# A graph layer's search for misplaced edges: four parts through PSUM in place of one pass in SBUF

## The diff under test

The search is cut into four parts of 404 columns, after turns 1 and 3 of block 0 and turns 1 and 2 of block 1. Each part copies its destinations into columns of the PSUM bank `ps_I` that were unused, and runs the four passes of the old search there: every pass reads or writes that PSUM area. Each part leaves one column of maxima, and the last part takes their maximum. The comparison of `settle_at` with `base_all` stays where it was (`find_early`). TensorE's transpose moves from the end of block 0 to the end of block 1, `set_flags` from turn 0 of block 1 to turn 0 of block 2, and TensorE's wait for the flags into `raw_turn`, which runs once in every block from block 2 on.

```diff
+    FAR = NTILE // 4
+        far_part = sb("far_part", [P, 4])
...
-            def find_far():
+            def find_far(part):
+                lo, n = part * FAR, FAR
+                work = ps_I[:, WIN:WIN + n]
+                tall = work.rearrange("p (k t) -> p k t", t=4)
+                part_base = base_f[:, lo // 4:(lo + n) // 4].unsqueeze(2).to_broadcast([P, n // 4, 4])
                 dve.wait_ge(idx_cast, 3)
-                relative(NCUT, NTILE)
-                far = dst_i[:].bitcast(F32)
-                dve.wait_ge(rel_ready, 2)
-                nc.vector.tensor_scalar(far, rel[:], 0.0, float(WIN - 1), ALU.max, ALU.min).then_inc(far_ready, 1)
-                dve.wait_ge(far_ready, 1)
-                nc.vector.tensor_tensor(far, far, rel[:], ALU.not_equal).then_inc(far_ready, 1)
-                dve.wait_ge(far_ready, 2)
-                nc.vector.scalar_tensor_tensor(out=far, in0=dst_f[:], scalar=1.0, in1=far, op0=ALU.add, op1=ALU.mult
-                                               ).then_inc(far_ready, 1)
-                dve.wait_ge(far_ready, 3)
-                nc.vector.tensor_reduce(farmax[:], far, AX.X, ALU.max).then_inc(farmax_ready, 1)
-
+                if part:
+                    dve.wait_ge(far_parts, part)
+                nc.vector.tensor_copy(work, dst_f[:, lo:lo + n]).then_inc(far_ready, 1)
+                dve.wait_ge(far_ready, 5 * part + 1)
+                nc.vector.tensor_tensor(rel[:, lo:lo + n].rearrange("p (k t) -> p k t", t=4), tall, part_base, ALU.subtract
+                                        ).then_inc(far_ready, 1)
+                dve.wait_ge(far_ready, 5 * part + 2)
+                nc.vector.tensor_scalar(work, rel[:, lo:lo + n], 0.0, float(WIN - 1), ALU.max, ALU.min).then_inc(far_ready, 1)
+                dve.wait_ge(far_ready, 5 * part + 3)
+                nc.vector.tensor_tensor(work, work, rel[:, lo:lo + n], ALU.not_equal).then_inc(far_ready, 1)
+                dve.wait_ge(far_ready, 5 * part + 4)
+                nc.vector.scalar_tensor_tensor(out=work, in0=dst_f[:, lo:lo + n], scalar=1.0, in1=work,
+                                               op0=ALU.add, op1=ALU.mult).then_inc(far_ready, 1)
+                dve.wait_ge(far_ready, 5 * part + 5)
+                nc.vector.tensor_reduce(far_part[:, part:part + 1], work, AX.X, ALU.max).then_inc(far_parts, 1)
+                if part == 3:
+                    dve.wait_ge(far_parts, 4)
+                    nc.vector.tensor_reduce(farmax[:], far_part[:], AX.X, ALU.max).then_inc(farmax_ready, 1)
+
+            def find_early():
...
+                    if isinstance(b, int) and (b, c) in ((0, 1), (0, 3), (1, 1), (1, 2)):
+                        find_far(((0, 1), (0, 3), (1, 1), (1, 2)).index((b, c)))
                     if isinstance(b, int) and (b, c) == (0, 2):
-                        find_far()
-                    if isinstance(b, int) and (b, c) == (1, 0):
+                        find_early()
+                    if isinstance(b, int) and (b, c) == (2, 0):
                         set_flags()
...
+                    pe.wait_ge(flag_ready, 1)
...
-                    if isinstance(b, int) and (b, c) == (0, 3):
+                    if isinstance(b, int) and (b, c) == (1, 3):
                         pe.wait_ge(farmax_ready, 1)
-                        pe.wait_ge(raw_ready, 2)
+                        pe.wait_ge(raw_ready, 4)
                         nc.tensor.transpose(ps_B[0:1, 0:P], farmax[:], ident[:]).then_inc(farT_ready, 1)
-                    if isinstance(b, int) and (b, c) == (1, 0):
-                        pe.wait_ge(flag_ready, 1)
```

More of the change, by code:

```diff
@@ L144, in gnn_program @@
         far_ready = sem("far_ready")
+        far_parts = sem("far_parts")
         eps_set = sem("eps_set")
```

## The computation

```python
h = jnp.maximum(_layernorm(x, axis=-1), 0.0)
node_t = h @ W_node + b_node
edge_t = edge_features @ W_edge + b_edge
messages = node_t[src] * edge_t
aggregated = jax.ops.segment_sum(messages, dst, num_segments=6250)
return x + aggregated @ W_out + b_out
```

## Baseline

| | us |
|---|---|
| median of the runs | 1978.96 (1978.64 to 1985.59) |
| profiled execution | 1977.4, span 1975.6 |
| GpSimd busy | 1482.7 (75%), of it the row gathers 1425.8 (1504 gathers, 948 ns each) |
| TensorE busy | 1740.5 (88%) |
| VectorE busy | 950.9 (48%) |
| ScalarE busy | 587.6 (30%) |

### Its profile

One profiled execution on the slowest core, in us unless ns is written; L12 is line 12 of the kernel. 1 busy time (PEld: TensorE's weight loads), 2 busy tenths in 40 slices (PEclk: granted clock), 3 DMA queues, 4 the chain that ended last, 5 costly groups with the idle time before them and its releaser, 6 DMA issues.

```text
span 1975.6 us, 49110 instructions
## 1 busy us (share of the span) xinstructions
PE 1740.5 (88%) x10495; PEld 1549.1 (78%) x10495; DVE 950.9 (48%) x2123; ACT 587.6 (30%) x1035; POOL 1482.7 (75%) x1571
## 2 busy tenths in 40 slices
PE   8879888899889888898898988888988988998987
PEld 6678787788778777787787887777877877887887
DVE  6455444444544445445444444444444544444444
ACT  6523232223223223232232232232222222232231
POOL 7777777777777777777777777777777777777775
PEclk9889999998998999999999998999998999998999
DMA  9755555555555555655555555555555555565554
GB/s 307 245 167 174 168 173 175 172 165 181 174 161 177 180 163 172 183 163 173 177 160 182 173 163 176 180 164 173 174 172 172 168 178 175 161 182 171 167 172 144
DMA packets 138497, 348.71 MB, mean 177 GB/s; under 512 B 36455, under 2 KB 57529, under 8 KB 138233
## 3 DMA queue, kind: packets, MB, share of 16 engines
q0 software_dynamic: 74976, 204.83, 35.3%
q1 hardware_dynamic: 50278, 132.01, 20.5%
q10 hardware_dynamic: 12978, 9.60, 1.7%
HBM read 333.45 MB, written 12.85 MB: 175 GB/s over the span
## 4 chain that ended last, share of the span: by engine, by line
POOL 27%; issue 23%; PE 19%; DMA 14%; ACTq 6%; DVE 6%; DVEq 2%; ACT 1%; SPq 1%; POOLq 0%
POOL gathered L394 27%; DMA gathered<-node_table,src_stage 14%; PE ps_A L989 9%; PE ps_E L975 7%; ACTq L519 5%; DVE msg L734 4%; PE ps_E L949 2%; DVEq L738 1%; ACT ps_E L479 1%; PE ps_E L939 1%; ACTq L516 1%; DMA x_ring<-row_at 1%; SPq L319 0%; ACT aT_sb L501 0%; DVE aggT L743 0%
## 5 line engine op out<-in xcount | busy, mean ns | idle before, releaser
L394 POOL DMA_INDIRECT gathered<-node_table,src_stage x1504 | 1425.8, 948 | 460.8 <-issue 426.5
L989 PEld LDWEIGHTS ps_A<-sel,msg 128*128 128x128 f32 x6440 | 887.8, 203 | 314.1 <-DVE msg L734 184.6
L989 PE MATMUL ps_A<-sel,msg 128*128 128x80 f32 x6440 | 890.5, 284 | 200.0 <-DVE msg L734 199.3
L975 PE MATMUL ps_E<-we_sb,e_sb 128*128 128x256 f32 x3224 | 918.6, 410 | 19.7 <-ACT ps_E L479 11.6
L479 ACT COPY ps_E<-bias 128x512 f32<-128x512 f32 x802 | 472.2, 589 | 1234.0 <-DVE msg L734 939.8
L734 DVE TENSOR_TENSOR msg<-ps_E,gathered 128x512 f32<-128x512 f32 x752 | 515.8, 686 | 511.7 <-DMA gathered<-node_table,src_stage 456.0
L975 PEld LDWEIGHTS ps_E<-we_sb,e_sb 128*128 128x128 f32 x3224 | 590.6, 203 | 75.5 <-ACT ps_E L479 13.8
L743 DVE TENSOR_TENSOR aggT<-aggT,ps_A 128x160 f32 x403 | 129.6, 322 | 350.2 <-PE ps_A L989 276.3
L697 DVE TENSOR_TENSOR sel<-ps_I,rel 128x320 f32<-128x320 f32 x403 | 193.8, 481 | 52.4 <-issue 44.5
L381 POOL DMA_INDIRECT raw<-in_x,src_early x50 | 47.5, 949 | 15.2 <-issue 14.9
L747 DVE COPY src_stage<-src_all 128x16 int32 (+1 forms) x100 | 19.4, 194 | 73.1 <-ACT aT_sb L501 73.1
(11 more groups left out here) (84 smaller groups left out, 284.0 us busy)
## 6 DMA issues: line engine op xcount, KB each, us to landing
e_sb<-in_edge SPq DMA_DIRECT2D x202, 512.0 KB
pair_rows<-node_table ACTq DMA_DIRECT2D x1664, 1.0 KB
pair_rows<-node_table SPq DMA_DIRECT2D x1664, 1.0 KB
x_ring<-node_table SPq DMA_DIRECT2D x1536, 1.0 KB
x_ring<-node_table ACTq DMA_DIRECT2D x1536, 1.0 KB
gathered<-node_table,src_stage POOLq DMA_INDIRECT x1508, 3.3
x_ring<-in_x SPq DMA_DIRECT2D x12, 512.0 KB, 6.1
node_table<-msg SPq DMA_DIRECT2D x24, 256.0 KB, 4.8
```

Source lines behind the costliest of these rows:

```text
L394: pool.indirect_dma_start(out=gathered[:, s, j, :], out_offset=None, in_=node_table, in_offset=bass.IndirectOffsetOnAxis(ap=src_stage[:, c ...
L975: last = nc.tensor.matmul(ps_E[j % 4][0:TE, t, :], e_sb[:, (j // 4) % 2, c * TE:(c + 1) * TE], we_sb[:], start=False, stop=True, skip_grou ...
L989: last = nc.tensor.matmul(ps_A[u % 2][:, h, 0:WIN], msg[0:TE, j % 4, t, h * P:(h + 1) * P], sel[0:TE, u % 2, 2 * r + t, :], start=(r == 0 ...
```

## Expected

GpSimd's 1504 row gathers, 0.95 us each with a 0.30 us gap, were taken to bound the kernel. 1978.96 us less 3.07 us of lengthened gathers gave about 1975.9 us, range 1973.8 to 1979.0.

## On the chip

Change in run time: -0.16%.

The changed kernel took 1975.97 us in the median of 22 runs, the kernel before 1978.85 us in as many: ratio 0.9984, 95% interval 0.9977 to 0.999, so 2.0 to 4.6 us faster. The run that left the profile is the slowest of the changed kernel's 22 (1980.27 us, span 1978.5 us): its first row gather starts at 74.34 us instead of 72.55, and its gathers follow each other at 1.2535 us instead of 1.2510. The six other traces, among them kernels with nearly the same code, show 1.251 us, so this is not the change's. What the change did is read from single gathers, not from the two spans.

What follows compares the result with a forecast made beforehand.

Steps and rivals of the forecast that it cites:

- an operand in PSUM keeps the gathers at their 0.95 us: GpSimd gathers beside the new search: passes with an operand in PSUM, all but the last tiny reduction, would not lengthen them.
- passes from SBUF to SBUF: Old search on VectorE: its whole-array passes from SBUF to SBUF were said to lengthen three gathers, by 3.07 us.
- The term of 3.07 us: Three gathers beside the old search took 2.08, 2.27 and 1.57 us in place of 0.95; this excess was to go.
- Nothing else on GpSimd: On GpSimd, only the 3.07 us of lengthened gathers was expected to go, and nothing else.
- The added work on VectorE lies off the path: VectorE's search: 3.6 us a part, some 14 us in four parts against about 8, would not move the end.
- the way to the other side: Parts hold back release of gather buffers; half of the 14 us returns as waits, about 1983 us; chance of slower 0.02.
- The sign that I had read as slack: Behind the old search, ScalarE waited 10.23 us for VectorE's next product, yet GpSimd's next gathers still kept their gap.
- The flags a block later: The later flags were said to be off the path, with no term in the sum.
- The shorter stalls of TensorE and ScalarE: TensorE's shorter stall was called off the path; ScalarE's old 10.23 us wait was said to leave GpSimd's gap unchanged.

## Afterwards

### Why the prediction was right

The forecast was 1975.9 us; the change took the kernel from 1978.85 to 1975.97 us, ratio 0.9984 (0.9977 to 0.999). That the two lie within 0.1 us is luck: the interval of the gain is 2.0 to 4.6 us, and the traces account for 2.6 us of it, where 3.07 were forecast.

**The main cause.** GpSimd issues its 1504 row gathers back to back, 0.95 us each with a gap of 0.30, for nearly the whole span, and so sets the end. While VectorE runs a pass that reads both of its inputs from SBUF, a gather that starts behind the pass's beginning stands until the pass is over, and ends 0.82 us later. The old search, five passes over up to 1616 columns in SBUF, lengthened three gathers to 2.08, 2.27 and 1.57 us, and all gathers together by 3.12 us. In the changed kernel that sum is 0.52 us. The 2.6 us between them are, within its interval, the measured gain.

**The step "an operand in PSUM keeps the gathers at their 0.95 us" held,** and it was shown by one input alone: 96 extra passes of 400 columns with both inputs in SBUF made the kernel before 0.33% slower (0.21 to 0.45) and lengthened 30 gathers by 6.4 us; with one of the inputs read from PSUM they changed nothing (ratio 0.9998, 0.9989 to 1.0007) and lengthened none. The Trainium skill, SBUF — State Buffer, section "Who interferes with whom", says that a VectorE instruction with two SBUF inputs contends with GpSimd's reads of SBUF, through a read interface that they share, and one with at most one SBUF input outside of the two-port modes does not. These traces agree: a gather that a two-input pass held ends 0.82 us after the end of the pass, and beside the old search's one-input reduction of 1.83 us a gather took 0.95 us. The same section tells of a probe in which `tensor_tensor` did not stall a DMA; here, with gathers that read their indices from SBUF, it does. That it is the reading of the indices that stands still is inferred, not shown.

**The condition "passes from SBUF to SBUF" was too wide, and "two inputs in SBUF" is a little too narrow.** The reduction also goes from SBUF to SBUF and held nothing. But two passes with a single input in SBUF did hold a gather in the kernel before: the old search's clamp by 0.33 us, the gather ending 0.12 us after it, and a cast of 404 columns on one partition by 0.03 us. Whether the two ran in a two-port mode, which that section excepts, no run here shows. In the changed kernel the clamp writes to PSUM, and no gather beside it was lengthened.

**The term of 3.07 us was right but its causes were two.** I had given all of it to the move into PSUM. With the parts cut and placed as in the change but working in SBUF, the trace lost 1.93 us, and the kernel ran at ratio 0.9988 (0.9979 to 0.9997): by one trace of each kernel the cutting alone was worth some 1.2 us and the PSUM columns the rest, while the times cannot tell this kernel from the change. The reason was then measured: since a gather stands until the pass ends, a longer pass both catches a gather more often and holds it longer. 24 passes of 1600 columns cost 23.1 us where 96 of 400, the same work, cost 6.4. My first estimate for the short passes, a fixed half of their time or 22 us, was wrong by that.

**"Nothing else on GpSimd" was nearly right.** A comparison of 403 columns on one partition stayed in SBUF, with two inputs there. In the kernel before it began after the gather beside it and did not hold it; in the changed kernel the phase between the engines had moved, and it lengthened a gather by 0.36 us. The addition of the last bias added 0.16.

**"The added work on VectorE lies off the path" held for four parts and would not hold for one piece.** A part took 3.66 us, 14.6 in all against about 8 before, and GpSimd's longest gap stayed 0.3 us. With the four parts in one stop of 15 us, still in PSUM, no gather beside them was lengthened, but GpSimd stood 7.2 us for free buffers, and the kernel was slower than before, ratio 1.0023 (1.0014 to 1.0032). That is the way to the other side that I had named, buffers held back. The sign that I had read as slack, that the gathers behind the old stop of 10 us kept their gap, said little: there the shortest time from the end of the product that freed a buffer to the gather was 1.11 us, and where GpSimd really waited it was 0.81, so the old stop had stayed inside of the ring's slack by 0.3 us. In the changed kernel the shortest was 3.62 us. So both halves of the change are needed: the PSUM columns make the search longer, and the cutting makes that free.

**The flags a block later** need no term of their own: with the flags as late but the parts in SBUF, 1.93 us of lost time on the gathers came back with the operands. What the later flags do alone was not tried. The shorter stalls of TensorE and ScalarE, which look much larger in the profile (ScalarE's 10.2 us wait for a product behind the search became 4.3 us at most behind a part), bought no time that the traces show: neither engine sets the end.

### What to carry to other kernels

Where GpSimd's DMA issue sets the end, look for gathers of more than their usual length, and at what VectorE ran when they should have ended; a pass there should have at most one input in SBUF, and spare PSUM columns can serve for the other. A pass with one input that goes from SBUF to SBUF is not always free: the clamp cost 0.33 us here, the reduction nothing. Where no PSUM is free, cut the passes shorter than the gathers' spacing: the same columns in quarters cost about a quarter. Place such work in pieces that fit the slack of the buffer ring, and check that slack against the gathers' pace after the change, not before it.

### What the hardware showed that I had not expected

A gather that meets a pass with two inputs in SBUF does not slow down in proportion: it stands until the pass ends and takes 0.82 us from there, in all 54 cases of the extra passes (0.813 to 0.831 us). All 54 had started 0.05 us or more behind the beginning of the pass; gathers that started earlier were not held by these passes. The loss is thus set by the phase between two engines, from 0.5 to 1.6 us for the same pass of 1.82 us, and from 0 to 0.4 us for one of 0.57. And the gathers' spacing was 1.251 us in six traces but 1.2535 in one, with the same instructions: over 1508 gathers that is 3.8 us, more than the whole change, so that the two profiled spans alone (1975.6 and 1978.5 us) would have told the opposite of the measured result.
